# New orders of stages, nine raw weights ahead, the table of tiles at once and 71 tiles, in a two-layer cross-attention and mixture-of-experts kernel

## Chip, cores and metric

The kernel runs on one core of one Trainium2 chip. The metric is the device time in microseconds (us) of one execution; lower is better. The core has five engines with queues of their own: TensorE (PE, matrix products), VectorE (DVE), ScalarE (ACT), GpSimd (POOL) and SyncE (SP, which here issues most DMAs). They run side by side and wait for each other on semaphores only.

## The reference, cut to what matters

`x` is [32, 256, 256] (sequences, tokens, channels), the context is [32, 77, 256].

```python
x = x + tanh(g_xattn[0]) * L0_xattn(layernorm(x), ctx)    # 16 heads, biases, scores scaled by 1/4
x = x + tanh(g_ffn[0])   * L0_ffn(layernorm(x))           # real(ifft(fft(x) @ w)) + bias: one 256 x 256 product
x = x + tanh(g_xattn[1]) * L1_xattn(layernorm(x), ctx)    # 16 heads, relative position bias on the scores
x = x + tanh(g_ffn[1])   * L1_moe(layernorm(x))

def moe(xf):                                              # xf: [8192, 256]
    scores = sigmoid(xf @ gate_w.T)
    sel = top_k(scores + expert_bias, 2)                  # 2 of 8 experts
    for e in range(8):                                    # hidden width 512
        w_t = sum(where(sel == e, scores[sel], 0))
        acc += square(relu((xf * w_t) @ w_up[e].T)) @ w_down[e].T
```

## The kernel before, in words

**First part, attention and gate.** The 32 sequences are worked on as 16 pairs; u = 0 or 1 is the sequence in the pair, l the layer. Each engine has functions for its stages: on PE `keys`, `values`, `queries`, `by_query` (scores with queries in rows, for the maxima), `turn_max`, `by_key` and `by_key_rest` (scores with keys in rows, in three passes of high and low parts), `less_max`, `sums`, `turn` (transposition), `rows_by`, `gate` and `ranks`; on DVE `maxima`, `divide`, `stats`, `norm`, `add_x`, `queries_lo`, `choose`, `best_two`, `columns`, `count_rows`, `places`; on ACT `exp`, `turned`, `queries_hi`, `max_turned`, `weigh`; on POOL `rstd`, `bias_x`, `spread`, `spread_rest`, `weights` and `send`, which scatters the weighed rows by expert into `sorted_rows` in HBM with indirect DMAs; on SP the loads and stores. One list written out by hand, `first_pass`, `one_pass`, `last_pass`, names all stages in one order, and each engine takes from it the stages that it has (`part1_order`, L780). `one_pass` is a hardware loop of 15 passes that works on the end of pair t and the beginning of pair n = t + 1. So the list is each engine's program order; what one engine waits for from another is a semaphore wait inside the stages. On PE, `hold` and `clear` (L1537, L1541) add the wait for the last reader of a PSUM bank.

**Handover.** The 16 raw expert weights (512 KB each, up and down of 8 experts) are loaded into `raw[n % RAWS]`, RAWS = 6 buffers that lie over memory which the first part no longer needs, and split into a high part by ACT (`part_hi`, L1191) and a low part by DVE (`part_lo`, L1447). `raw_early` (L916) loads the first six, `raw_late` (L925) each of the others when the buffer has been split. When the last counts are known (`row_ends`), SP stores zero rows behind each expert's rows (`close`, L931, eight stores). `tile_rows` (L1413) makes the table of tiles on DVE: for each tile of 256 rows the first row and the expert. It is a chain of small instructions in which each waits for the one before (`link`, L1248).

**Second part, tiles.** NT = 72 tiles (64 full ones and up to one more for each of 8 experts; those that aren't needed read idle rows). For each, SP loads `xe`, PE transposes it (`x_turn`), multiplies by the up weights (`up`) and the down weights (`down`) in three passes each, ACT and DVE make the parts between, and POOL adds the rows to the output by two indirect DMAs (`add`, L1087) after `apart` (L1096) has waited for those of the tiles before. SP's first load waits for the table, for all stores of `close` (`ended`) and for all scatters (L942 to L951).

The order's core for what follows, in `one_pass`:

```python
run("rows_by", n, 0, 0)
run("by_key", n, 1, 0)
...
run("turn_max", n, 1, 0)
...
run("less_max", n, 1, 0)
...
run("by_key_rest", n, 1, 0)
run("turn", n, "t1", 0)
```

Of the kernel before, what the change touches and what calls it, by code (L numbers as in the profile page):

```python
# [12 lines left out]
P = 128  # L13
B, T, D = 32, 256, 256
# [22 lines left out]
NT = 2 * TOK // ROWS + E  # L37
# [4 lines left out]
RAWS = 6  # L42
# [43 lines left out]
WQ0, WK0, WO0, WQ1, WK1, WO1, WF, WV0, WV1 = range(9)  # L86
# [3 lines left out]
def build(nc, a, out):  # L90
# [11 lines left out]
    with keep:  # L102
# [29 lines left out]
        tile_no, rows_f, expert_f, past = (sbuf(keep, name, [1, NT]) for name in ("tile_no", "rows_f", "expert_f", "past"))  # L132

# [9 lines left out]
        bias_t_f = sb1("bias_t_f", [P, G, NC, NJ * PK])  # L143

# [22 lines left out]
        x_new = [sb1(f"x_new{u}", [P, NC, D]) for u in range(2)]  # L167
        xs = [sb1(f"xs{u}", [P, NC, D]) for u in range(2)]
        turned_s = [sb1(f"turned_s{u}", [P, NK, T]) for u in range(2)]
# [73 lines left out]
        y = [sb2(f"y{i}", [P, NB, D]) for i in range(RING)]  # L243
        xt_hi = [sb2(f"xt_hi{i}", [P, NK, ROWS], F32R) for i in range(2)]
        xt_lo = [sb2(f"xt_lo{i}", [P, NK, ROWS], F32R) for i in range(2)]
        up_hi = sb2("up_hi", [P, E, NK * HID], F32R)
# [6 lines left out]
        own_hi = [sb2(f"own_hi{i}", [P, NK, HID], F32R) for i in range(2)]  # L253
        own_lo = [sb2(f"own_lo{i}", [P, NK, HID], F32R) for i in range(2)]
        xe = [sb2(f"xe{i}", [P, NB, ROW]) for i in range(RING)]
        ids = [sb2(f"ids{i}", [P, NB], U32) for i in range(RING)]
# [33 lines left out]
        def first_pass(run, n):  # L290
# [28 lines left out]
            run("by_query", n, 1, 0, 1)  # L319
            run("sums", n, 0, 0, 1, 0)  # L320
            run("sums", n, 0, 0, 1, 1)
            run("turned_start", n, 0)
# [3 lines left out]
            run("by_key_rest", n, 1, 0)  # L326
# [3 lines left out]
            run("spread", n, 0, 1)  # L330
            run("rstd", n, 0, 1)
            run("maxima", n, 0, 0, 1)
            run("bias_x", n, 0, 0)
            run("spread_rest", n, 0, 1)
            run("bias_x", n, 0, 1)
            run("spread", n, 1, 0)
            run("spread", n, 1, 1)
            run("rstd", n, 1, 0)
# [4 lines left out]
            run("spread_rest", n, 1, 1)  # L343
            run("rstd", n, 2, 0)
            run("spread_rest", n, 1, 0)
            run("rstd", n, 1, 1)
            run("turn", n, "t1", 0)
            run("less_max", n, 1, 0)
# [5 lines left out]
            run("queries_hi", n, 0, 0, 1)  # L354
            run("queries_lo", n, 1, 0, 0)
            run("maxima", n, 1, 0, 0)
            run("queries_lo", n, 1, 0, 1)
            run("divide", n, 0, 0, 0)
            run("maxima", n, 1, 0, 1)
            run("divide", n, 0, 0, 1)  # L360
# [5 lines left out]
            run("max_turned", n, 0, 0)  # L366
            run("turned_start", n, 1)
            run("exp", n, 0, 0, 0)
            run("stats", n, 2, 0)
            run("exp", n, 0, 0, 1)  # L370
            run("queries_hi", n, 1, 0, 0)
            run("queries_hi", n, 1, 0, 1)
            run("exp_rest", n, 0, 0)
# [5 lines left out]
            run("exp_rest", n, 1, 0)  # L379
            run("norm", n, 2, 0)  # L380
            run("divide", n, 1, 0, 0)
# [10 lines left out]
        def one_pass(run, t, n):  # L392

            run("sums", t, 1, 0, 1, 1)
            run("turn", t, "t2", 0)
            run("query_bias", t, 0, 0)
            run("queries", t, 0, 1)
# [31 lines left out]
            run("by_query", t, 1, 1, 1)  # L429
            run("turned", t, "t1", 1)  # L430
            run("exp_rest", t, 0, 1)
# [22 lines left out]
            run("values", n, 0)  # L454
            run("turn_max", t, 1, 1)
            run("key_bias", t, 1)
# [17 lines left out]
            run("rows_by", t, 2, 1)  # L474
            run("by_key_rest", n, 0, 0)
            run("ranks", t, 0)
# [346 lines left out]
        def _(sp):  # L823
# [92 lines left out]
            def raw_early(t):  # L916
# [5 lines left out]
                for n in range(RAWS):  # L922
                    load_raw(n)
# [892 lines left out]
```

## Time and profile before

| | us |
|---|---|
| median of three runs | 1843.98 |
| lowest and highest | 1839.39, 1844.61 |
| the profiled execution | 1842.13 |
| its span, first to last instruction | 1840.3 |
| busy in it: PE, DVE, ACT, POOL | 1659.8, 1095.0, 760.7, 733.6 |
| mean granted clock of PE, share of full | 0.968 |

The profile is one execution, so parts are counted against its own 1842.13 us, of which 1.8 us lie around the span. Busy time is the union of an engine's instructions; a busy PE can still be slow where its clock is granted at half. Times in rows are us from the span's start.

### The profile page before, as it was taken

Reading aid. Unit: us, or ns where it says so; the run is one execution under the profiler, and the core shown is the slowest. Engines: PE = TensorE matmul, PEld = TensorE weight load, DVE = VectorE, ACT = ScalarE, POOL = GpSimd, SP = SyncE. Lnnn points to the kernel's source line nnn. Section 1 sums busy time; section 2 is a strip of 40 time slices with the busy share of each in tenths; the row PEclk is TensorE's granted clock in tenths of the full one; section 3 lists DMA queues with packets and bytes.
Section 4 is the critical chain, followed back from the end, with each engine's and each line's share of the span. In section 5 each row is a group of like instructions: output and inputs, shape, how many; then the busy total and the mean of one; then the engine's idle time right before and its main releaser. Section 6 shows DMA issues by size and latency. Waiting matters only on the chain.

```text
span 1840.3 us, 42198 instructions
## 1 busy us (share of the span) xinstructions
PE 1659.8 (90%) x14034; PEld 1469.9 (80%) x14035; DVE 1095.0 (60%) x2852; ACT 760.7 (41%) x1330; POOL 733.6 (40%) x1003
## 2 busy tenths in 40 slices
PE   5798999989899898999989899998719999999996
PEld 3687777878777787878778777786619999999996
DVE  2465656656665655666566565665556666666663
ACT  1332333323332332333333233332426777767674
POOL 3133343343343434333343334334123554545454
PEclk9999999989999998999999899998959999999998
DMA  4310101011011111101111010103163555555553
GB/s 117 75 34 24 39 20 45 18 47 33 23 39 26 46 27 30 39 17 39 26 47 33 23 39 20 45 18 101 47 171 70 90 84 83 88 83 86 85 86 46
DMA packets 174253, 96.98 MB, mean 53 GB/s; under 512 B 103057, under 2 KB 167953, under 8 KB 174225
## 3 DMA queue, kind: packets, MB, share of 16 engines
q1 hardware_dynamic: 147344, 60.88, 13.8%
q0 software_dynamic: 26880, 35.73, 11.9%
q8 instruction: 16, 0.26, 0.1%
q14 instruction: 13, 0.10, 0.0%
HBM read 44.77 MB, written 46.76 MB: 50 GB/s over the span
## 4 chain that ended last, share of the span: by engine, by line
PE 58%; issue 17%; POOL 13%; DVE 5%; ACT 3%; DMA 2%; SPq 1%; POOLq 0%; DVEq 0%; ACTq 0%
PE bank L1513 24%; PE scores L1513 11%; POOL sorted_rows L1074 4%; PE bank L1703 4%; PE scores L1703 3%; PE bank L1569 3%; PE scores L1660 3%; POOL rstd L1013 2%; PE scores L1647 2%; POOL x L1022 2%; PE bank L1753 2%; ACT routed L1188 1%; PE scores L1685 1%; DMA out<-y,ids 1%; PE scores L1628 1%
## 5 line engine op out<-in xcount | busy, mean ns | idle before, releaser
L1093 POOL DMA_INDIRECT out<-y,ids x144 | 225.6, 1567 | 261.7 <-ACT y L1224 178.1
L1150 ACT ACTIVATE turned_x<-bank 128x512 f32<-128x512 f32 x160 | 95.6, 597 | 369.6 <-PE bank L1569 369.6
L1346 DVE TENSOR_REDUCE mx<-scores 128x16 f32<-128x1232 f32 x128 | 183.6, 1434 | 70.1 <-PE scores L1628 69.6
L1513 PE MATMUL bank<-w,turned_x 128*128 128x256 f32 x768 | 201.8, 409 | 10.6 <-ACT turned_x L1150 10.5
L1487 DVE SCALAR_TENSOR_TENSOR h<-scores,relu 128x512 f32<-128x512 f32 x144 | 99.6, 692 | 169.6 <-ACT relu L1217 169.2
L1013 POOL TENSOR_TENSOR rstd<-var,half_power 128x2 f32<-128x2 f32 x96 | 67.8, 706 | 318.1 <-DVE var L1302 317.8
L1513 PEld LDWEIGHTS bank<-w,turned_x 128*128 128x128 f32 x768 | 146.7, 201 | 34.3 <-ACT turned_x L1150 12.9
L1074 POOL DMA_INDIRECT sorted_rows<-routed,place x128 | 129.4, 1011 | 110.8 <-ACT routed L1188 43.8
L1513 PE MATMUL bank<-down_hi,ht_hi 128*128 x576 | 168.7, 293 | 1.0 <-ACT y L1224 1.0
L1513 PE MATMUL scores<-xt_hi,own_hi 128*128 128x256 f32 x576 | 164.5, 286 | 3.4 <-DVE xt_lo L1478 3.4
L1513 PE MATMUL scores<-xt_lo,own_hi 128*128 128x256 f32 x576 | 164.3, 285 | 0.0
L1513 PE MATMUL scores<-xt_hi,own_lo 128*128 128x256 f32 x576 | 164.3, 285 | 0.0
L1513 PE MATMUL bank<-down_lo,ht_hi 128*128 x576 | 162.9, 283 | 0.0
L1513 PE MATMUL bank<-down_hi,ht_lo 128*128 x576 | 162.8, 283 | 0.0
L1167 ACT ACTIVATE pr<-scores 128x1024 f32<-128x1024 f32 x128 | 127.2, 1024 | 57.4 <-PE scores L1670 57.2
L1703 PE MATMUL bank<-vb,pr 128*128 128x136 f32 x1024 | 135.1, 283 | 4.9 <-DMA vr<-v_rows 4.9
L1703 PEld LDWEIGHTS bank<-vb,pr 128*128 128x128 f32 x1024 | 128.2, 192 | 8.4 <-DMA vr<-v_rows 5.3
L1703 PE MATMUL scores<-vb,pr 128*128 128x136 f32 x1024 | 133.9, 281 | 0.0
L1161 ACT ACTIVATE neg_mx<-scores 128x256 fp32r<-128x256 f32 x64 | 24.6, 384 | 249.3 <-PE scores L1637 249.3
L1703 PEld LDWEIGHTS scores<-vb,pr 128*128 128x128 f32 x1024 | 124.4, 190 | 1.5
L1328 DVE TENSOR_TENSOR x<-x,bank 128x512 f32<-128x512 f32 x64 | 44.0, 688 | 128.5 <-PE bank L1513 100.1
L1513 PEld LDWEIGHTS scores<-xt_hi,own_hi 128*128 128x128 f32 x576 | 111.7, 194 | 4.0 <-issue 4.0
(204 smaller groups left out, 4115.9 us busy)
## 6 DMA issues: line engine op xcount, KB each, us to landing
xe<-sorted_rows SPq DMA_DIRECT2D x72, 257.0 KB, 2.7
x_new<-x_rows SPq DMA_DIRECT2D x32, 256.0 KB, 2.8
out<-x_end SPq DMA_DIRECT2D x32, 256.0 KB, 2.2
raw<-w_up_t SPq DMA_DIRECT2D x8, 512.0 KB, 6.7
raw<-w_down_t SPq DMA_DIRECT2D x8, 512.0 KB, 7.8
ctx<-ctx_t SPq DMA_DIRECT2D x32, 77.0 KB
vb<-v_rows SPq DMA_DIRECT2D x64, 38.5 KB
sorted_rows<-zero_rows SPq DMA_DIRECT2D x9, 257.0 KB, 8.2
```

Source lines behind the costliest of these rows:

```text
L1013: pool.tensor_tensor(rstd[u][:], var[u][:], half_power[:], ALU.pow).then_inc(sem(f"rstd_ready{u}"), 1)
L1074: pool.indirect_dma_start(out=sorted_rows, out_offset=bass.IndirectOffsetOnAxis(ap=place[u][:, j, c:c + 1], axis=0), in_=routed[u][:, j, c ...
L1093: pool.indirect_dma_start(out=acc, out_offset=bass.IndirectOffsetOnAxis(ap=ids[j % RING][:, b:b + 1], axis=0), in_=y[j % RING][:, b], in_o ...
L1150: act.activation(turned_x[u][:].rearrange("p k t -> p (k t)"), bankA[:], ACT.Copy).then_inc(sem(f"t_ready{u}"), 1)
L1167: act.activation(pr[u][:, 2 * n:2 * n + 2].rearrange("p j g t -> p (j g t)"), sc[:, 2 * n:2 * n + 2, :].rearrange("p b n -> p (b n)"), ACT ...
L1328: dve.tensor_tensor((x_end if s == 2 else x)[u][:].rearrange("p c d -> p (c d)"), x[u][:].rearrange("p c d -> p (c d)"), bankB[:], ALU.add ...
L1346: dve.tensor_reduce(mx[u][:, g, :, 0:2 * NC], sc[:, 0:NJ, 0:NC * PK].rearrange("p j (h s) -> p j h s", s=S), AX.X, ALU.max).then_inc(sem(f ...
L1487: dve.scalar_tensor_tensor(out=h[b][:], in0=sc[:, NB * (j % 2) + b, :], scalar=0.0, in1=relu[b][:], op0=ALU.max, op1=ALU.mult)\
L1513: last = pe.matmul(dst, w_, m, start=n == 0, stop=n == len(pairs) - 1)
L1569: last = pe.transpose(bankA[:, k * T + c * P:k * T + (c + 1) * P], rows[:, c, k * P:(k + 1) * P], ident[:])
L1660: pe.matmul(sc[:, j, g * T:(g + 1) * T], k_, q_, start=l == 0 and g == 0 and n == 0, stop=False)
L1703: pe.matmul(o[:, g * GV:(g + 1) * GV], pr[u][:, j, g, part], vb[:, l, u, first:first + GV], start=g == 0 and j == 0, stop=False)
```

## The change

- The lists of all three passes are set anew. In `one_pass`, on PE: `queries` ahead of `query_bias`, `key_bias` ahead of `turn_max` for (t, 1), `ranks` ahead of `by_key_rest`, `turn_max` ahead of `by_key` for (n, 1). On POOL: `spread(n, 0, 0)` ahead of `bias_x(n, 0, 0)`. On DVE, ACT and SP: pairs of the same kind side by side, and some stages one or two places later or earlier.
- RAWS is 9: nine raw weights are loaded in `raw_early` (the last three after further waits), and `x_new`, `xs` and `turned_s` move in memory so that the nine buffers lie over what is free. The second part's tiles move accordingly; SP waits for nine `part_lo`, ACT for twelve, before they touch that memory.
- In the last pass `raw_late` 9 and 10 stand before the first `close`; `store_x(t, 1)` comes sooner; `weigh(t, 1, 0)` stands before `part_hi` 9; `count_rows`, `stats` and `places` stand before `part_lo` 1 and 2.
- `tile_rows` keeps only the counts for each expert and comes right after `row_ends`; the table itself is made in `tile_table_of` for all experts at once.
- NT is 71.

```diff
-NT = 2 * TOK // ROWS + E
+NT = 2 * TOK // ROWS + E - 1
-RAWS = 6
+RAWS = 9
+RAWS_FIRST = 6
-WQ0, WK0, WO0, WQ1, WK1, WO1, WF, WV0, WV1 = range(9)
+WQ0, WK0, WO0, WQ1, WK1, WF, WV0, WV1, WO1 = range(9)
...
@@ one_pass @@
             run("turn", t, "t2", 0)
+            run("queries", t, 0, 1)
             run("query_bias", t, 0, 0)
-            run("queries", t, 0, 1)
...
+            run("key_bias", t, 1)
             run("turn_max", t, 1, 1)
-            run("key_bias", t, 1)
...
+            run("ranks", t, 0)
             run("by_key_rest", n, 0, 0)
-            run("ranks", t, 0)
...
+            run("spread", n, 0, 0)
             run("bias_x", n, 0, 0)
-            run("spread", n, 0, 0)
...
+            run("turn_max", n, 1, 0)
             run("by_key", n, 1, 0)
+            run("stats", n, 0, 1)
             run("stats", t, 3, 0)
             run("value_rows", n, 0)
-            run("stats", n, 0, 1)
-            run("queries_lo", n, 0, 0, 0)
             run("maxima", n, 0, 0, 0)
             run("norm", t, 3, 0)
             run("divide", t, 1, 1, 0)
             run("maxima", n, 0, 0, 1)
-            run("turn_max", n, 1, 0)
-            run("queries_lo", n, 0, 0, 1)
+            run("queries_lo", n, 0, 0, 0)
             run("divide", t, 1, 1, 1)
+            run("queries_lo", n, 0, 0, 1)
...
+            run("queries_lo", n, 1, 0, 1)
             run("maxima", n, 1, 0, 0)
-            run("queries_lo", n, 1, 0, 1)
...
+            run("exp", n, 1, 0, 1)
             run("turned", n, "t1", 0)
-            run("exp", n, 1, 0, 1)
             run("exp_rest", n, 1, 0)
+            run("turned", n, "t2", 0)
             run("weigh", t, 1, 0)
-            run("turned", n, "t2", 0)
             run("weigh", t, 1, 1)
             run("load_x", n, 0)
+            run("load_x", n, 1)
             run("loads", n)
             run("values_out", t, 1)
-            run("load_x", n, 1)
             run("divide", n, 1, 0, 0)
             run("norm", n, 2, 0)
+            run("divide", n, 1, 0, 1)
             run("places", t, 1)
-            run("divide", n, 1, 0, 1)
@@ last_pass @@
-            run("raw_early", t)
+            run("raw_early", t, 0)
...
+            run("raw_early", t, 8)
...
-            run("raw_late", t, 6)
-            run("raw_late", t, 7)
-            run("raw_late", t, 8)
+            run("raw_late", t, 9)
             run("store_x", t, 0)
             run("row_ends", t)
+            run("tile_rows", t)
             run("places", t, 1)
...
-            run("raw_late", t, 9)
...
+            run("raw_late", t, 10)
             run("close", t, 0)
-            run("raw_late", t, 10)
             run("close", t, 1)
             run("raw_late", t, 11)
+            run("raw_late", t, 12)
             run("close", t, 2)
+            run("store_x", t, 1)
             run("close", t, 3)
...
             run("part_lo", t, 12)
-            run("store_x", t, 1)
-            run("raw_late", t, 15)
-            run("tile_rows", t)
+            run("tile_table_of", t)
             run("part_lo", t, 13)
@@ tile_rows @@
-                after(dve.tensor_scalar(rows_f[:], tile_no[:], float(ROWS), None, ALU.mult))
-                after(dve.tensor_scalar(expert_f[:], tile_no[:], until[0:1, 0:1], None, ALU.is_ge))
-                for e in range(1, E):
-                    after(dve.tensor_scalar(past[:], tile_no[:], until[0:1, e - 1:e], None, ALU.is_ge))
-                    after(dve.scalar_tensor_tensor(out=rows_f[:], in0=past[:], scalar=step_of[0:1, e - 1:e], in1=rows_f[:],
-                                                   op0=ALU.mult, op1=ALU.add))
-                    if e > 1:
-                        after(dve.tensor_tensor(expert_f[:], expert_f[:], past[:], ALU.add))
...
+            def tile_table_of(t):
+                after = link
+                after(dve.tensor_tensor(past_each[:], tile_no[:, None, :].to_broadcast([1, E - 1, NT]),
+                                        until[0:1, 0:E - 1, None].to_broadcast([1, E - 1, NT]), ALU.is_ge))
+                after(dve.tensor_reduce(expert_f[:], past_each[:].rearrange("p e n -> p n e"), AX.X, ALU.add))
+                dve.tensor_copy(tile_table[:, NT:2 * NT], expert_f[:])
+                after(dve.tensor_tensor(past_each[:], past_each[:], step_of[0:1, 0:E - 1, None].to_broadcast([1, E - 1, NT]), ALU.mult))
+                after(dve.tensor_reduce(rows_f[:], past_each[:].rearrange("p e n -> p n e"), AX.X, ALU.add))
...
+                dve.tensor_scalar(tile_table[:, 2 * NT + 1:3 * NT], past[:, 1:NT], float(NB * 16), None, ALU.mult).then_inc(sem("table_ready"), 1)
```

## Rows read from the trace of the kernel before

**Rows 1.** The page: PE's granted clock in 40 slices, in tenths.
```profile
PEclk9999999989999998999999899998959999999998
```

**Rows 2.** Windows: stretch, its length, then each engine's busy time; clock, DMA share, GB/s.
```profile
367.94:450.60 82.66, 77.64 (x643) 65.43 (x642) 48.90 (x142) 26.50 (x50) 30.89 (x52) 0.94 0.13 31
1163.76:1242.02 78.26, 73.03 (x643) 61.98 (x642) 48.91 (x142) 26.49 (x50) 30.86 (x52) 1.00 0.13 33
380.00:387.00 7.00, 7.00 (x36) 5.81 (x40) 3.16 (x12) 0.78 (x2) 0.00 (x0) 0.51 0.11 37
```

**Rows 3.** PE's timeline in one pass: start, duration in us, then the wait before.
```profile
1174.23 0.46 PE L1628 MATMUL scores<-kb_hi,q_hi 32*128 32x154 f32 x8 [0.63 <-DVE mx L1346]
1175.78 0.66 PE L1569 MATMUL bank<-ident,xn 128*128 128x128 f32 x4 [1.09 <-DVE xn L1356]
...
1177.12 2.00 PE L1513 MATMUL bank<-w,turned_x 128*128 128x256 f32 x8
...
1180.88 0.67 PE L1670 MATMUL scores<-neg_mx,expand 32*128 32x128 f32 x16 [0.47 <-ACT neg_mx L1161]
...
1182.96 0.66 PE L1569 MATMUL bank<-ident,xn 128*128 128x128 f32 x4 [0.20 <-DVE xn L1318]
...
1184.31 1.99 PE L1513 MATMUL bank<-w,turned_x 128*128 128x256 f32 x8 [0.55 <-ACT turned_x L1150]
...
1216.71 0.66 PE L1569 MATMUL bank<-ident,xs 128*128 128x128 f32 x4
```

**Rows 4.** DVE's timeline at the handover.
```profile
1357.10 0.18 DVE L1416 CAST tile_no<-tile_table 1x72 f32<-1x72 int32 x1
...
1368.14 0.18 DVE L1445 CAST tile_table<-expert_f 1x72 int32<-1x72 f32 x1
...
1370.52 1.21 DVE L1450 TENSOR_TENSOR down_lo<-raw,down_hi 128x1024 fp32r<-128x1024 f32 x1
```

**Rows 5.** SP's timeline at the handover.
```profile
1353.06 3.27 SPq L936 DMA_DIRECT2D sorted_rows<-zero_rows  x3
1369.29 15.61 SPq L960 DMA_DIRECT2D xe<-sorted_rows  x5
```

**Rows 6.** PE's timeline, the first product of the tiles.
```profile
1374.99 0.55 PE L1513 MATMUL scores<-xt_hi,own_hi 128*128 128x256 f32 x1 [1.75 <-DVE xt_lo L1478]
```

**Rows 7.** Windows of the handover and of the tiles.
```profile
1340.00:1362.00 22.00, 0.00 (x0) 0.00 (x0) 9.18 (x28) 6.11 (x6) 6.32 (x6) 0.50 1.03 276
1362.00:1364.00 2.00, 0.00 (x0) 0.00 (x0) 1.75 (x8) 0.23 (x1) 0.00 (x0) 0.50 0.18 44
1372.15:1812.36 440.21, 436.80 (x3644) 436.22 (x3645) 273.20 (x494) 305.11 (x491) 213.40 (x137) 0.99 0.53 83
```

**Rows 8.** POOL's timeline, the first scatter of tiles 70 and 71.
```profile
1825.24 1.56 POOL L1093 DMA_INDIRECT out<-y,ids  x1 [3.08 <-DMA out<-y,ids]
...
1831.77 1.56 POOL L1093 DMA_INDIRECT out<-y,ids  x1 [3.11 <-DMA out<-y,ids]
```

**Rows 9.** DVE's timeline in the same pass as rows 3.
```profile
1164.01 0.17 DVE L1392 TENSOR_TENSOR place_e<-bank,run 128x16 f32<-128x16 f32 x1 [0.41 <-PE bank L1727]
...
1165.43 0.17 DVE L1406 CAST place<-place_f 128x4 uint32<-128x4 f32 x1
...
1169.59 2.76 DVE L1318 TENSOR_SCALAR xr<-x_end,mv,rstd 128x256 f32<-128x256 f32 x2 [1.85 <-POOL rstd L1013]
...
1214.24 0.73 DVE L1309 TENSOR_SCALAR xs<-x_new,mv,rstd 128x256 f32<-128x256 f32 x2
```

**Rows 10.** POOL's timeline in that pass.
```profile
1166.46 1.05 POOL L1074 DMA_INDIRECT sorted_rows<-routed,place  x1 [2.89 <-ACT routed L1188]
...
1168.82 0.73 POOL L1013 TENSOR_TENSOR rstd<-var,half_power 128x2 f32<-128x2 f32 x1
...
1221.22 0.70 POOL L1034 TENSOR_TENSOR kb_hi<-k_hi,masks 128x308 fp32r<-128x308 f32 x1
```

**Rows 11.** ACT's timeline in that pass.
```profile
1164.45 1.69 ACT L1188 ACTIVATE routed<-xr,weight 128x256 f32<-128x256 f32 x4
```

More of the change, by code:

```diff
@@ L143, in build @@
         bias_t_f = sb1("bias_t_f", [P, G, NC, NJ * PK])
+        x_new = [sb1(f"x_new{u}", [P, NC, D]) for u in range(2)]
+        xs = [sb1(f"xs{u}", [P, NC, D]) for u in range(2)]
+        turned_s = [sb1(f"turned_s{u}", [P, NK, T]) for u in range(2)]
         vb = sb1("vb", [P, 2, 2, G * VG])
@@ L242, in build @@
         h = [sb2(f"h{b}", [P, HID]) for b in range(NB)]
-        y = [sb2(f"y{i}", [P, NB, D]) for i in range(RING)]
+        own_first = sb2("own_hi0", [P, NK, HID], F32R)
         xt_hi = [sb2(f"xt_hi{i}", [P, NK, ROWS], F32R) for i in range(2)]
         xt_lo = [sb2(f"xt_lo{i}", [P, NK, ROWS], F32R) for i in range(2)]
+        y = [sb2(f"y{i}", [P, NB, D]) for i in range(RING)]
+        xe = [sb2(f"xe{i}", [P, NB, ROW]) for i in range(RING)]
+        ids = [sb2(f"ids{i}", [P, NB], U32) for i in range(RING)]
         up_hi = sb2("up_hi", [P, E, NK * HID], F32R)
@@ L330, in first_pass @@
             run("spread", n, 0, 1)
+            run("maxima", n, 0, 0, 1)
+            run("bias_x", n, 0, 1)
             run("rstd", n, 0, 1)
-            run("maxima", n, 0, 0, 1)
-            run("bias_x", n, 0, 0)
             run("spread_rest", n, 0, 1)
-            run("bias_x", n, 0, 1)
             run("spread", n, 1, 0)
             run("spread", n, 1, 1)
+            run("bias_x", n, 0, 0)
             run("rstd", n, 1, 0)
@@ L342, in first_pass @@
             run("value_rows", n, 1)
-            run("spread_rest", n, 1, 1)
             run("rstd", n, 2, 0)
             run("spread_rest", n, 1, 0)
+            run("spread_rest", n, 1, 1)
             run("rstd", n, 1, 1)
+            run("less_max", n, 1, 0)
+            run("by_key_rest", n, 1, 0)
             run("turn", n, "t1", 0)
-            run("less_max", n, 1, 0)
             run("rows_by", n, 1, 0)
@@ L354, in first_pass @@
             run("queries_hi", n, 0, 0, 1)
+            run("maxima", n, 1, 0, 0)
             run("queries_lo", n, 1, 0, 0)
-            run("maxima", n, 1, 0, 0)
             run("queries_lo", n, 1, 0, 1)
             run("divide", n, 0, 0, 0)
+            run("divide", n, 0, 0, 1)
             run("maxima", n, 1, 0, 1)
-            run("divide", n, 0, 0, 1)
             run("add_x", n, 0, 0)
@@ L379, in first_pass @@
             run("exp_rest", n, 1, 0)
+            run("divide", n, 1, 0, 0)
             run("norm", n, 2, 0)
-            run("divide", n, 1, 0, 0)
             run("bias", n)
@@ L563, in one_pass @@
             run("sums", n, 1, 0, 0, 1)
+            run("exp", t, 1, 1, 1)
             run("queries_hi", n, 0, 0, 0)
-            run("exp", t, 1, 1, 1)
             run("queries_hi", n, 0, 0, 1)
@@ L619, in last_pass @@
             run("key_bias", t, 0)
+            run("turn_max", t, 0, 1)
             run("by_key", t, 0, 1)
-            run("turn_max", t, 0, 1)
             run("turn", t, "t1", 1)
@@ L650, in last_pass @@
             run("key_bias", t, 1)
+            run("divide", t, 0, 1, 0)
             run("maxima", t, 1, 1, 0)
+            run("maxima", t, 1, 1, 1)
             run("queries_lo", t, 1, 1, 0)
-            run("maxima", t, 1, 1, 1)
-            run("divide", t, 0, 1, 0)
             run("exp", t, 0, 1, 0)
@@ L951, in _ @@
             sp.wait_ge(sem("ended"), 16 * (E + 1))
+            sp.wait_ge(sem("part_lo"), RAWS)
             def load(k, i):
@@ L1236, in _ @@
             act.wait_ge(sem("part_hi"), 2 * E)
+            act.wait_ge(sem("part_lo"), RAWS + 3)
             act.wait_ge(sem("table_ready"), 1)
@@ L1270, in _ @@
             dve.wait_ge(sem("consts"), 12)
+            link(dve.tensor_copy(tile_no[:], tile_table[:, 0:NT]))
             def bias(first):
@@ L1465, in _ @@
                 "best_two": best_two, "columns": columns, "count_rows": count_rows, "places": places, "row_ends": row_ends,
-                "tile_rows": tile_rows, "part_lo": part_lo,
+                "tile_rows": tile_rows, "tile_table_of": tile_table_of, "part_lo": part_lo,
             }, loop)
```

68 lines of the change are left out of this document (36 added, 32 removed).

## The prediction

> **What bounds the kernel now.** The page comes first: the line of TensorE's (PE's) granted clock [rows 1] is at or near full speed except in a few slices and in slices 30 and 31 of 40, where the first part hands over to the second. So there are three things to cost: the fifteen passes of the first part's loop, the handover, and the tiles.
>
> Second, the windows, cut where the product of `ranks` starts in successive passes (for u = 0). An ordinary pass takes 78.26 us with PE busy for 73.03 us at full clock; one of the others takes 82.66 us at a mean of 0.94 [rows 2]. Of the fourteen full passes between these starts three are of the long kind, ten are ordinary, and the first took 81.36 us. In the long one the clock is at half (1.2 instead of 2.4 GHz) for the stretch from 380 to 387 us [rows 2], right after the two waits that [rows 3] show at the same place of a later, ordinary pass: 0.63 us for `maxima` and 1.09 us for `divide`, 1.72 us together. A long pass costs 4.4 us more.
>
> Third, PE's timeline in an ordinary pass [rows 3]. The waits of this stretch are 0.63, 1.09, 0.47, 0.20 and 0.55 us. The reader is to see what each waits for: three of them (`xn` of `divide`, `xn` of `norm`, `turned_x`) end chains through VectorE (DVE), GpSimd (POOL) and ScalarE (ACT), which PE's order can't shorten; only the 0.47 us for `neg_mx` comes from the order in which PE asked for the turned maxima.
>
> Fourth, the handover. DVE makes the table of tiles from 1357.10 to 1368.32 us, then splits 13 to 15 until 1371.7 us [rows 4]. SP may load the first `xe` only after the table: it issues at 1369.29 us [rows 5], and the first product of the tiles starts at 1374.99 us [rows 6]. Meanwhile the DMA engines are saturated from 1340 to 1362 us (share 1.03, 276 GB/s) and nearly done in the two us after, so that I take 1364.0 us for their end [rows 7]; the last three `close` stores are issued at 1353.06 us [rows 5].
>
> Fifth, the end: the last two tiles' scatters start 6.53 us apart, each waiting for the DMA of the one before [rows 8]. Between the first and the last transposition of `xe` lie 71 tiles in 440.21 us [rows 7], 6.20 us each on PE, so at the very end the scatter chain is the slower one.
>
> **The change, part by part.**
>
> One tile less. The bound 2·8192/256 + 7 = 71 is enough, since 8 experts waste less than a tile each. At the end the scatter of tile 71 disappears, whose start was 6.53 us after that of tile 70 [rows 8]: -6.5 us. Bounds: PE's 6.2 us if the chain of scatters were short of slack, 6.6 us with the row's rounding.
>
> The table. `tile_rows` keeps some 15 linked instructions of 0.17 us (with the link about 3 us) and goes to just after `row_ends`; `tile_table_of` has 12 instructions. Eight are on 71 elements or fewer and cost what such ones do now, 0.18 us for the first and the last of the old table [rows 4], about 0.25 us with the link. Four are on 7 x 71 = 497 elements of one partition. The nearest row for these is the two halves of a normalisation, 2 x 256 elements a partition in 0.73 us [rows 9]; I take 0.65 us each. Sum 8 x 0.25 + 4 x 0.65 = 4.6 us, bounds 3 us (all twelve at 0.25 us) and 9 us (a strided read at half that speed or less). In place of 11.2 us on the path there are 4.6 us, and they now stand before the landing of the last weights and not after it: cover is the DMA stretch of [rows 7]. If the cover were gone they would cost 4.6 us. The 3 us in front of `places` for the last pair delay its scatters (`send`), which queue on POOL, and the `close` stores don't wait for them. They have until the drain's end, so they cost nothing.
>
> Nine raw weights early. Raws 6 to 8 are loaded with the first six, at a time when nothing waits for DMA. `raw_late` now starts at 9, and with 9 and 10 ahead of the first `close` only 11 to 15 are issued after `ends_ready`, five where there were six. One raw is 0.524 MB; at the 276 GB/s of [rows 7] that is 1.9 us. The queue drains at 1364.0 - 1.9 = 1362.1 us. The last raw stands before the last three `close` stores, so it is split on DVE by about then too. Now SP's wait on `ended` comes last and not the table. From the table's end to the issue of the load were 1369.29 - 1368.32 = 0.97 us [rows 4, 5], so the load goes at 1363.1 us, 6.2 us sooner, and what follows it (2.7 us of landing, transposition, two copies, 1374.99 - 1369.29 = 5.70 us in all [rows 5, 6]) is unchanged: -6.2 us. Bounds: -4.3 us if the drain is no shorter; -11 us if only DVE's chain counts, since that loses the whole table. I take 6.2 because the DMA rows are of this very stretch.
>
> A wait for nine (`part_lo`) is added to SP, and one for twelve to ACT; both counts are reached before the last weights and cost nothing.
>
> Orders in the loop. PE: `turn_max` before `by_key` for (n, 1) takes away the 0.47 us wait [rows 3]. But the turn of `t1` behind it waits for `xn`, which comes 3.84 us after the end of `rows_by` (1177.12 + 2.00 to 1182.96) whatever PE does in between; its wait of 0.20 us becomes about 0.7 to 1.0 us. Gain 0, bound -0.2. `queries` before `query_bias` exchanges one filler between two waits: 0. `key_bias` before `turn_max` for (t, 1): PE had no wait there, 0, bounds ±0.1. `ranks` before `by_key_rest` gives DVE its input over 1 us sooner. `place_e` waited 0.41 us for it and `place` ended at 1165.60 [rows 9]; the POOL scatter that needs it began at 1166.46 us, then `rstd` at 1168.82 [rows 10], `xr` at 1169.59 [rows 9], `maxima`, and the 0.63 and 1.09 us waits of PE. With the 0.4 us gone the scatter waits for ACT's first two scalings instead: these start at 1164.45 and the four take 1.69 us [rows 11], so two are done by about 1165.35. That gives 0.25 us, less 0.07 us for `by_key_rest` starting later. I take -0.2 us a pass, 15 passes: -3 us; bounds 0 and -6 us (0.4 us a pass).
>
> POOL: `spread(n, 0, 0)` no longer queues behind `bias_x`, so its pair, at 1221.22 [rows 10], moves to about 1213.9 us, beside DVE's `norm_start` at 1214.24 [rows 9]. The row for two such engines side by side is bad: the pair of `xr` takes 2.76 us beside POOL's back-to-back work, the same kind of pair 0.73 us at 1214.24 [rows 9]. Even 1 us late `xs` is ready at 1216.0, before PE turns it at 1216.71 [rows 3]. So 0, bound +0.3 us a pass. The Trainium skill (page "SBUF — State Buffer", section "SBUF: two separate sides") has a rule for it: VectorE in a two-port mode and GpSimd take one port pair by an exclusive lock for the whole instruction. The trace agrees with its 2.76 us; by the rule `xs` would wait for at most the two `spread` instructions, and the sum stays.
>
> The other moves on DVE, ACT and SP (`queries_lo` behind `maxima`, `exp` pairs together, `places` and `weigh` later, `load_x(n, 1)` sooner) shift work inside waits of their own engines by 0.4 to 1.5 us. `places` for u = 1 makes POOL's scatters 1.5 us later, and the `rstd` behind them has 2 us of room: 0. The first and last pass: 0, bounds ±1 us.
>
> Sum: -6.5 - 6.2 - 3 = -15.7 us. The profiled execution took 1842.13 us (span 1840.3), 1.85 us below the median of 1843.98, and the three runs spread over 5.2 us, about one long pass. From the median: 1828 us.
>
> **The rivals.** (A) The long passes vanish. Their two waits come to 1.54 instead of 1.72 us, with PE's low clock after 1.72 us in only one pass of four; a little less idle may keep it from falling. Three long passes at 4.4 us: -13.2 us more, 1815 us. For it: the low clock in the loop starts at this place. Against: it takes a small difference to decide.
> (B) The low clock moves to the turn of `t1`. The 0.47 us saved there joins the 0.20 and 0.55 us waits [rows 3] to some 1.3 to 1.6 us close together, and more passes are long. Three more give +13.2: 1841 us, no change. This is also the rival on the other side: from eight long passes of fifteen instead of three (+22 us) the kernel is slower, 1850 us. The Trainium skill's page "TensorE: Matmul & The Clock Gate", section "HAM oscillation — how this bites in real kernels", tells of loops whose recurring waits bring the low clock back each time; the long passes here agree.
> (C) The handover gives little: SP's closes and weights keep their place, the scatters that now come 2 to 3 us later fall into the drain behind the raws, and it ends no sooner than 1364 us or up to 2 us later, for a gain of 2 to 4 us. 1831 us.
> (D) A new wait in the loop of 0.5 us a pass, from `spread` against DVE or `less_max` behind the later `turn_max(t, 1)`: +7.5 us, 1836 us.
>
> **How the numbers follow.** Within 0.3% (5.5 us) a measurement of this kernel can't be told from no change. Chances: the forecast 0.42 (its own range 1822 to 1834); A 0.23; B 0.15, of which 0.05 beyond the turn to slower; C 0.10; D 0.10. The range takes in A and D and part of B: 1811 to 1839 us. Faster by over 0.3%: forecast, A, C, most of D and a little of B, 0.85. Within: 0.10. Slower: 0.05.
>
> **What would show it.** In the profile after: 71 tiles; `tile_table_of` of about 4.6 us that ends before the DMA goes quiet; SP's first load of `xe` released by the `close` stores, some 6 us sooner against the last `by_key_rest`; a pass of about 78.1 us with no wait for `neg_mx` and a longer one for `xn` of `norm`. The prediction is wrong if the number of long passes changes by more than one, if an ordinary pass is longer than 78.3 us, or if DVE's table still ends after the drain.

## The result, and the profile after

The changed kernel takes 1834.89 us (median of 19 runs, 1827.56 to 1842.4), the one before 1843.98 us in the same comparison (19 runs, 1837.93 to 1850.84). The ratio is 0.9958, 95% interval 0.9944 to 0.9972, which is -7.7 us; the two medians lie 9.1 us apart. The forecast was 1828 us. The time lies in the range of 1811 to 1839 us and is faster by over 0.3%, but only about half of the gain of 15.7 us came.

The two profiled executions show where it went. I cut them where PE's product of `ranks` starts (u = 0) in the first and in the last pass. Before, the stretch between these took 1192.2 us and what follows 518.1 us; after, 1201.0 and 505.0 us. So the end gained 13.1 us (forecast 12.7), and the loop, which was to gain 3 us, lost 8.8; the stretch ahead of the first `ranks` became 1.8 us longer (130.1 and 131.9 us). The profiled pair thus differs by only 2.4 us (1842.13 and 1839.72 us): the profiled execution of the changed kernel took 4.8 us more than the median. At some 2.1 us a low pass over a clean one (15 x 77.99 = 1169.9 us against 1201.0), an execution of median length has about two low passes fewer than the fifteen shown below; that is an estimate. Medians over many executions say the same as the profiles with smaller numbers (below).

**The loop.** The page's line of the granted clock looks better than [rows 1], which has some slices at 8: here 9 stands in all slices of the loop. But 9 is 0.9 or more, so a small loss in every slice doesn't show.

```profile
PEclk9899999999999999999999999999959999999998
```

The windows of two successive passes and of seven us in the first of them (columns as in [rows 2]):

```profile
613.20:693.65 80.45, 75.74 (x641) 64.38 (x640) 49.14 (x142) 26.83 (x52) 30.94 (x53) 0.96 0.13 32
693.65:772.88 79.23, 74.19 (x641) 62.95 (x640) 49.16 (x142) 26.82 (x52) 30.94 (x53) 0.98 0.13 33
626.20:633.00 6.80, 6.80 (x34) 5.64 (x38) 3.30 (x12) 1.17 (x3) 0.00 (x0) 0.52 0.25 24
```

Before, ten of the fourteen full passes had the clock at 1.00 and took 78.26 us. In this execution of the changed kernel no pass has: all fifteen contain one stretch at the lower level (1.2 GHz), of 6.8 us from 13.0 to 13.3 us after `ranks`, or of 3.4 us from 14.1 to 14.8 us after it (the last has 6.8 us from 14.3). They take 80.4 to 81.1 or 79.2 to 79.7 us (the last 79.1). PE's timeline of the second pass, whose low stretch begins at 708.4 us:

```profile
705.38 0.46 PE L1647 MATMUL scores<-kb_hi,q_hi 32*128 32x154 f32 x8 [0.83 <-DVE mx L1366]
706.54 0.65 PE L1588 MATMUL bank<-ident,xn 128*128 128x128 f32 x4 [0.70 <-DVE xn L1376]
...
707.88 3.25 PE L1532 MATMUL bank<-w,turned_x 128*128 128x256 f32 x8
710.93 0.63 PE L1656 MATMUL scores<-ident,mx 128*128 128x128 f32 x2
...
712.46 0.57 PE L1689 MATMUL scores<-neg_mx,expand 32*128 32x128 f32 x16
...
714.95 0.66 PE L1588 MATMUL bank<-ident,xn 128*128 128x128 f32 x4 [0.70 <-DVE xn L1338]
...
716.29 1.99 PE L1532 MATMUL bank<-w,turned_x 128*128 128x256 f32 x8 [0.55 <-ACT turned_x L1168]
...
724.05 1.99 PE L1532 MATMUL bank<-turned_x,w 128*128 128x256 f32 x8 [0.69 <-ACT turned_x L1168]
...
728.71 0.68 PE L1634 MATMUL scores<-bias_t,ident_b 128*128 128x308 bf16 x4 [1.05 <-issue]
```

Against [rows 3], `turn_max` (L1656) stands ahead of `by_key`, and `less_max` waits no longer. `rows_by` takes 3.25 us for its eight products instead of 2.00: the clock falls in it. Each of the waits in these rows is 1.1 us or less. What precedes the fall are the same two waits as before, for `maxima` and `divide`, 0.83 + 0.70 us here against 0.63 + 1.09 in [rows 3]. Their sum became smaller and the clock falls more often.

**The handover.** SP's, DVE's and PE's timelines, and one piece of the chain that ended last:

```profile
1359.69 4.56 SPq L953 DMA_DIRECT2D sorted_rows<-zero_rows  x3
1374.56 1.64 SPq L978 DMA_DIRECT2D xe<-sorted_rows  x2
```

```profile
1360.13 0.66 DVE L1451 TENSOR_TENSOR past_each<-tile_no,until 1x497 f32<-1x497 f32 x1
1360.82 1.03 DVE L1453 TENSOR_REDUCE expert_f<-past_each 1x71 f32<-1x497 f32 x1
...
1365.03 0.18 DVE L1464 TENSOR_SCALAR tile_table<-past 1x70 int32<-1x70 f32 x1
```

```profile
1380.08 0.55 PE L1532 MATMUL scores<-xt_hi,own_hi 128*128 128x256 f32 x1 [1.50 <-DVE xt_lo L1497]
```

```profile
1362.81 10.80 DMA sorted_rows<-zero_rows
```

The table takes 5.1 us, from 1360.13 to 1365.2. It is long done when the last zero row lands, 10.8 us after its issue, at 1373.6 us. That store releases the first load of `xe`. Windows of this stretch show DMA at 0.96 from 1362 to 1372 us and 0.07 behind it, where [rows 7] had the drain end about 1364 us in another count of time:

```profile
1362.00:1372.00 10.00, 0.00 (x0) 0.00 (x0) 5.46 (x12) 3.03 (x3) 0.00 (x0) 0.50 0.96 259
1372.00:1374.50 2.50, 0.00 (x0) 0.00 (x0) 1.27 (x2) 1.33 (x3) 0.00 (x0) 0.50 0.07 16
```

From the last `ranks` for u = 0 (1322.28 us before, 1332.95 after) to SP's issue the time was 47.0 us and is 41.6 us.

**The end.** POOL's timeline, first scatter of tiles 69 and 70, the last two of 71 counted from 0, 6.48 us apart, as [rows 8]:

```profile
1823.02 1.56 POOL L1111 DMA_INDIRECT out<-y,ids  x1 [3.09 <-DMA out<-y,ids]
...
1829.50 1.56 POOL L1111 DMA_INDIRECT out<-y,ids  x1 [3.06 <-DMA out<-y,ids]
```

### The profile page after: what moved, and what is told of

It is laid out like the page before. It is cut to its first block, busy times and chain, and to the rows that moved or that the text cites. A ratio compares the mean times of both kernels' runs of the same rounds, so it can differ in the third digit from the quotient of the medians.

```text
span 1837.9 us, 42008 instructions
## 1 busy us (share of the span) xinstructions
PE 1663.4 (91%) x13982; PEld 1475.1 (80%) x13983; DVE 1094.0 (60%) x2827; ACT 761.4 (41%) x1323; POOL 730.9 (40%) x1001
## 3 DMA queue, kind: packets, MB, share of 16 engines
q1 hardware_dynamic: 147072, 60.62, 13.6%
## 4 chain that ended last, share of the span: by engine, by line
PE 63%; issue 15%; POOL 11%; ACT 5%; DMA 2%; DVE 2%; SPq 1%; POOLq 0%; ACTq 0%; DVEq 0%
PE bank L1532 25%; PE scores L1532 11%; PE bank L1722 5%; PE scores L1722 5%; POOL sorted_rows L1092 4%; PE bank L1588 3%; ACT routed L1206 3%; PE scores L1679 2%; POOL rstd L1031 2%; PE scores L1666 2%; PE bank L1772 2%; PE scores L1704 1%; PE scores L1726 1%; PE bank L1726 1%; POOL kb_hi L1052 1%
## 5 line engine op out<-in xcount | busy, mean ns | idle before, releaser
L1532 PE MATMUL bank<-w,turned_x 128*128 128x256 f32 x768 | 217.2, 432 | 11.1 <-ACT turned_x L1168 11.0
L1532 PEld LDWEIGHTS bank<-w,turned_x 128*128 128x128 f32 x768 | 155.8, 213 | 38.1 <-ACT turned_x L1168 13.6
```

What stands on the lines that cost most here:

```text
L1532: last = pe.matmul(dst, w_, m, start=n == 0, stop=n == len(pairs) - 1)
```

## The experiments

Three series of 4 to 12 executions a kernel, each compared with 20 to 28 executions of the kernel before in its series (medians 1843.8, 1842.8 and 1843.1 us). "Low in" counts the passes of the one profiled execution, of fifteen, that contain a stretch at 1.2 GHz; "clean" is the length of one without; "loop" and "end" are the two stretches of the profiled execution named above. The medians span more executions than the counts: turn_max_ahead_alone was profiled at 1833.87 us, 4.7 us below its median, maxima_and_divide_sooner at 1817.93 us, 3.8 us above.

| kernel | median us | ratio (95%) | low in | clean | loop | end |
|---|---|---|---|---|---|---|
| before (first and last pass among the low) | 1843.98 | 1 | 5 | 78.26 | 1192.2 | 518.1 |
| changed | 1834.89 | 0.9958 (0.9944 to 0.9972) | 15 | - | 1201.0 | 505.0 |
| old_loop_order | 1830.25 | 0.9928 (0.9906 to 0.9949) | 5 | 78.22 | 1192.7 | 505.5 |
| new_loop_order_alone | 1850.38 | 1.0036 (1.0022 to 1.005) | 13 | 77.99 | 1196.7 | 519.0 |
| one_tile_less_alone | 1839.14 | 0.9971 (0.9956 to 0.9986) | 6 | 78.26 | 1196.7 | 511.8 |
| old_pe_order_in_loop | 1834.46 | 0.9958 (0.9943 to 0.9973) | 6 | 78.14 | 1193.6 | 505.1 |
| turn_max_back | 1835.7 | 0.9964 (0.995 to 0.9977) | 12 | 77.99 | 1196.9 | 504.8 |
| ranks_back | 1837.61 | 0.9974 (0.9957 to 0.9992) | 13 | 78.15 | 1199.8 | 505.5 |
| queries_and_key_bias_back | 1847.31 | 1.0023 (1.001 to 1.0036) | 10 | 77.99 | 1208.5 | 505.2 |
| queries_ahead_alone | 1842.18 | 0.9993 (0.998 to 1.0006) | 14 | 78.28 | 1203.9 | 504.8 |
| turn_max_ahead_alone | 1838.61 | 0.9974 (0.9959 to 0.9988) | 7 | 78.23 | 1196.0 | 504.8 |
| maxima_and_divide_sooner | 1814.16 | 0.9841 (0.9828 to 0.9854) | 9 | 77.70 | 1178.5 | 505.7 |
| sooner_with_queries_and_ranks | 1806.33 | 0.9825 (0.9803 to 0.9847) | 4 | 77.57 | 1168.4 | 506.0 |
| after_with_maxima_sooner | 1815.66 | 0.9854 (0.9838 to 0.987) | 11 | 77.43 | 1178.8 | 505.7 |

**old_loop_order** takes `first_pass` and `one_pass` of the kernel before on all engines and leaves the rest as changed.

> The changed kernel with the first pass and the loop's pass in the old order on all engines; the handover, the memory, the nine raw weights and the 71 tiles stay new. Theory L (the loop's new order costs time, because PE's clock now falls in every pass; handover and tile give 13 us): passes of 78.3 us with some three of 82.7 again, the end as in the changed kernel, so 1844 - 13 = 1831 us, ratio to before 0.993. Theory V (the loop's order is indifferent over many executions and the profiled pair only caught different draws of the clock; the handover and the tile give about 9 us): 1835 us, ratio 0.995, the same as the changed kernel.

**new_loop_order_alone** is the opposite: the kernel before with only the changed `one_pass`.

> The kernel before with nothing changed but the order in the loop's pass, on all engines. Theory L: the clock falls to half once in each pass, passes of 79.6 to 80.7 us, the loop some 4 to 9 us longer: 1848 to 1853 us. Theory V: 1844 us within 2. My prediction said 1841 for this part.

Theory L holds in both. The handover with the tile is worth 13.3 us by the ratio, and 4.6 us by the medians (5.6 by the ratios, whose intervals just overlap) are lost again in the changed kernel; alone the loop's order costs 6.6 us, with an interval from 4.1 to 9.2. The counts aren't those of one odd execution: the mean granted clock was 0.967 to 0.969 in the five executions of old_loop_order, and 0.957 to 0.966 in the nineteen of the changed kernel. Two passes of new_loop_order_alone show both sides, in windows:

```profile
852.67:930.66 77.99, 72.57 (x642) 61.87 (x640) 49.13 (x142) 26.80 (x52) 30.92 (x53) 1.00 0.13 33
1008.65:1089.12 80.47, 75.73 (x641) 64.33 (x640) 49.11 (x142) 26.79 (x52) 30.92 (x53) 0.96 0.13 32
```

The new order is quicker while the clock stays up: 77.99 us against 78.26, 0.27 us a pass where I had forecast 0.2. PE's low clock costs 2.5 us in the other kind.

**one_tile_less_alone**:

```diff
-NT = 2 * TOK // ROWS + E
+NT = 2 * TOK // ROWS + E - 1
```

> The kernel before with 71 tiles in place of 72 and nothing else. The forecast's term: one scatter less at the end, 6.5 us: 1837.5 us, ratio 0.9965. Rival (the tile is worth less, since the scatters' chain has slack that PE's products fill): 4 us or less, 1840 us.

The end is 6.3 us shorter in the profile (518.1 to 511.8), the ratio gives 5.3 us, and its interval reaches from 2.6 to 8.1. The forecast's 6.5 stands.

**old_pe_order_in_loop** leaves the other engines' new orders (PE has four moves in the pass, not the six of the expectation):

```diff
-            run("queries", t, 0, 1)
             run("query_bias", t, 0, 0)
+            run("queries", t, 0, 1)
...
-            run("key_bias", t, 1)
             run("turn_max", t, 1, 1)
+            run("key_bias", t, 1)
...
-            run("ranks", t, 0)
             run("by_key_rest", n, 0, 0)
+            run("ranks", t, 0)
...
-            run("turn_max", n, 1, 0)
             run("by_key", n, 1, 0)
+            run("turn_max", n, 1, 0)
```

> The changed kernel with PE's order in the loop's pass as before (all six moves of PE undone) and the other engines' orders new. If PE's own moves bring the half clock into each pass: most passes have it no more, passes of about 78.3 us, the loop 4 to 9 us shorter than the changed kernel's, 1826 to 1831 us. If the other engines' moves bring it (queries_lo behind maxima makes the chain to the queries and to the turn later): passes of 79.6 to 80.7 us stay and the time is 1835 us.

The pattern of before is back: five low passes of 82.6 to 82.9 us and the last one, instead of fifteen of 79.1 to 81.1. So in the profiles it is PE's own moves that bring the half clock into every pass, and without them the loop is 7.4 us shorter (1193.6 against 1201.0). By the medians it is no gain (1834.5 against 1834.9 us): a low pass is now dearer, and the profile of the changed kernel was one of its longer executions. My expectation of 1826 to 1831 us missed that. It also takes 4.2 us more than old_loop_order, which differs in the other engines' orders and in the first pass, though its clean passes are shorter; the runs don't show why.

**turn_max_back, ranks_back, queries_and_key_bias_back** each undo one part of that diff.

> The changed kernel with turn_max for (n, 1) back behind by_key in the loop's pass, all else as changed. Theory T (this move brings the half clock into each pass: with it the small transposed products of turn_max stand closer behind the waits for maxima and divide, and the wait for xn of norm grows from 0.2 to about 1.0 us): most passes take about 78.0 us with three to five long ones, the loop some 5 to 8 us shorter in the profile than the changed kernel's 1201 us, 1831 us or less. Theory Q (queries ahead of query_bias, or ranks, brings it): no change from the changed kernel's 1835 us, passes of 79.6 to 80.7 us.

> The changed kernel with ranks for (t, 0) back behind by_key_rest. The forecast's term: this move alone gave 0.2 us a pass, by its input for DVE's places. So a pass without the half clock 0.2 us longer, 1835 + 3 = 1838 us if the clock behaves as before. If this move brings the half clock into each pass (its wait pair 0.82 and 0.70 us lies closer together than 0.63 and 1.09): fewer passes with it, 1831 us.

> The changed kernel with query_bias back ahead of queries for (t, 0) and turn_max back ahead of key_bias for (t, 1). Theory T: no change of the clock's pattern, 1835 us within 2. Theory Q: the wait of 0.69 us in front of queries becomes 0.16 and 0.56 again with work between, and most passes keep the full clock: 1831 us or less.

Theory T falls as the sole cause: with `turn_max` back 12 of 15 passes are still low and the time is the same. `ranks` back makes a clean pass 0.16 us longer (78.15 against 77.99), the forecast's term; the time is 2.7 us longer, within the intervals. The third is the surprise. It is 12 us slower than the changed kernel and slower than before, though fewer passes are low. Nine of its ten low passes take 82.0 to 82.6 us, because each has a second stretch, of 3.4 us from 37 us after `ranks`.

**queries_ahead_alone** and **turn_max_ahead_alone** start from old_loop_order and make one move.

```diff
+            run("queries", t, 0, 1)
             run("query_bias", t, 0, 0)
-            run("queries", t, 0, 1)
```

```diff
+            run("turn_max", n, 1, 0)
             run("by_key", n, 1, 0)
-            run("turn_max", n, 1, 0)
```

> As old_loop_order (1830 us), with one move of PE in the loop's pass: queries for (t, 0) ahead of query_bias. In old_loop_order a long pass had two stretches at half clock, the second of 3.4 us from 36 us after ranks, behind PE's waits of 0.16, 0.56 and 1.05 us. Theory S (this move takes the second stretch away, but a pass then ends 1.6 us sooner and the next one meets the first stretch again): long passes of some 80.9 us without the second stretch, more of them than four, time within 4 us of 1830. Rival (the move alone is harmless and only removes the second stretch): four or five passes of 80.9 us, 1824 us. Rival to both (it changes nothing, long passes of 82.7 us): 1830 us.

> As old_loop_order (1830 us), with one move of PE in the loop's pass: turn_max for (n, 1) ahead of by_key. The prediction's step: gain 0, the wait for neg_mx goes, the wait for xn of norm grows from 0.2 to some 0.8 us, passes of 78.25 us. If the move brings the half clock more often by the joined waits: more than six long passes, 1838 us or more. If it is harmless as turn_max_back (1835.7 against 1834.9 us) suggests: 1830 us.

Windows of old_loop_order: a clean pass, a low one, and its two low stretches:

```profile
765.74:843.96 78.22, 73.04 (x643) 61.95 (x642) 48.84 (x142) 26.53 (x50) 30.89 (x52) 1.00 0.13 33
922.20:1004.79 82.59, 77.57 (x643) 65.37 (x641) 48.87 (x142) 26.54 (x50) 30.88 (x52) 0.94 0.13 31
934.40:941.00 6.60, 6.60 (x32) 5.41 (x34) 2.83 (x11) 0.78 (x2) 0.00 (x0) 0.50 0.14 40
958.30:961.50 3.20, 3.20 (x16) 2.22 (x14) 1.71 (x2) 0.00 (x0) 2.47 (x4) 0.50 0.23 82
```

The same four of queries_ahead_alone:

```profile
534.99:613.26 78.27, 73.03 (x643) 61.96 (x641) 48.83 (x142) 26.53 (x50) 30.85 (x52) 1.00 0.13 33
694.37:775.32 80.95, 75.86 (x643) 64.22 (x642) 48.80 (x142) 26.53 (x50) 30.84 (x52) 0.96 0.13 32
707.20:713.80 6.60, 6.60 (x40) 5.16 (x39) 3.17 (x14) 0.62 (x2) 0.00 (x0) 0.50 0.14 40
730.90:734.10 3.20, 3.20 (x23) 2.69 (x20) 2.36 (x3) 0.39 (x1) 1.95 (x2) 1.00 0.23 82
```

The first stretch is the same in both; the second, 36 us after `ranks`, is at full clock in the new order. Such a low pass takes 1.6 us less. A clean pass is as long as before (78.27, 78.22), so the waits are only exchanged: 0.69 and 1.10 us for 0.16, 0.56 and 1.06. And yet the kernel loses 12 us against old_loop_order, since 14 passes are low instead of 5 (five of them with a first stretch of 3.4 us only, 79.7 to 79.9 us). Theory S holds in its first half; its allowance of 4 us was far too small. `turn_max` alone makes a clean pass neither longer nor shorter, as forecast, and puts 7 passes low instead of 5. By the medians it costs 8 us, by the profiled executions 3.2 (1833.87 against 1830.69 us), so in most executions more passes are low than in the profiled one.

**maxima_and_divide_sooner** asks whether the waits that stand ahead of the fall are needed at all. DVE's timeline of old_loop_order there:

```profile
452.20 0.17 DVE L1322 TENSOR_SCALAR var<-mv 128x2 f32<-128x2 f32 x1
454.22 2.74 DVE L1338 TENSOR_SCALAR xr<-x_end,mv,rstd 128x256 f32<-128x256 f32 x2 [1.85 <-POOL rstd L1031]
456.88 0.47 DVE L1359 SCALAR_TENSOR_TENSOR q_lo<-bank,bq,q_hi 128x256 fp32r<-128x256 f32 x1
457.27 1.43 DVE L1366 TENSOR_REDUCE mx<-scores 128x16 f32<-128x1232 f32 x1
458.62 0.47 DVE L1359 SCALAR_TENSOR_TENSOR q_lo<-bank,bq,q_hi 128x256 fp32r<-128x256 f32 x1
...
459.91 0.42 DVE L1376 TENSOR_TENSOR xn<-scores,rden 128x256 f32<-128x256 f32 x1
```

DVE idles 1.85 us for POOL's `rstd`, then takes 2.74 us for the pair of `xr`, and only then comes to what PE waits for. The edit, in `one_pass` on DVE:

```diff
+            run("maxima", n, 1, 0, 0)
             run("norm", t, 3, 1)
-            run("queries_lo", n, 1, 0, 0)
-            run("maxima", n, 1, 0, 0)
-            run("queries_lo", n, 1, 0, 1)
             run("divide", n, 0, 0, 0)
             run("divide", n, 0, 0, 1)
+            run("queries_lo", n, 1, 0, 0)
+            run("queries_lo", n, 1, 0, 1)
             run("maxima", n, 1, 0, 1)
```

> As old_loop_order, and in the loop's pass DVE takes maxima (n, 1, 0, 0) ahead of norm (t, 3, 1), and both divides of (n, 0) ahead of the two queries_lo of (n, 1). DVE stands idle for 1.85 us in front of norm (it waits for rstd on POOL) while the scores that maxima reads are ready within it, and the second xr of norm takes 2.0 us beside POOL's work. If DVE's order sets PE's waits of 0.6 and 1.1 us: the first goes, the second shrinks to some 0.5, a pass takes 1.2 to 1.6 us less, and with these waits the half clock goes too (theory W: the waits bring the clock down): 1830 - 20 - 10 = 1800 us. If the chain goes on through rstd and turn t3 instead (xr later by 1 us, PE waits for it): same as old_loop_order, 1830 us.

PE's two waits in old_loop_order, and DVE's and PE's timelines with the edit:

```profile
458.84 0.46 PE L1647 MATMUL scores<-kb_hi,q_hi 32*128 32x154 f32 x8 [0.61 <-DVE mx L1366]
460.39 0.66 PE L1588 MATMUL bank<-ident,xn 128*128 128x128 f32 x4 [1.09 <-DVE xn L1376]
```

```profile
611.11 1.44 DVE L1366 TENSOR_REDUCE mx<-scores 128x16 f32<-128x1232 f32 x1 [2.95 <-PE scores L1647]
612.47 1.58 DVE L1338 TENSOR_SCALAR xr<-x_end,mv,rstd 128x256 f32<-128x256 f32 x2
...
614.87 0.43 DVE L1376 TENSOR_TENSOR xn<-scores,rden 128x256 f32<-128x256 f32 x1
615.21 0.87 DVE L1359 SCALAR_TENSOR_TENSOR q_lo<-bank,bq,q_hi 128x256 fp32r<-128x256 f32 x2
```

```profile
614.10 0.66 PE L1588 MATMUL bank<-ident,xr 128*128 128x128 f32 x4 [0.52 <-DVE xr L1338]
614.69 0.46 PE L1647 MATMUL scores<-kb_hi,q_hi 32*128 32x154 f32 x8
615.54 0.63 PE L1588 MATMUL bank<-ident,xn 128*128 128x128 f32 x4 [0.39 <-ACT turned_x L1168]
```

A low and a clean pass of it, in windows:

```profile
524.91:604.18 79.27, 74.75 (x644) 62.90 (x642) 47.61 (x142) 26.53 (x50) 30.89 (x52) 0.98 0.14 32
604.18:681.88 77.70, 73.15 (x644) 61.93 (x642) 47.64 (x142) 26.52 (x50) 30.89 (x52) 1.00 0.14 33
```

The waits of 0.61 and 1.09 us became 0.52 and 0.39. A clean pass takes 77.70 us. That is 0.52 us less, not the 1.2 to 1.6 I expected, because PE now waits for `xr`. But the stretch behind `divide` is gone from fourteen passes. Only the last pass has it, where the handover begins and PE's first wait is 2.36 us. What is left is a stretch of 3.4 us from 32.4 to 32.9 us after `ranks` in eight passes, behind the waits of 0.16, 0.56 and 1.05 us, at 1.57 us each. In all it is 16 us less than old_loop_order, of which the shorter clean pass makes about 7.8 us (15 x 0.52) and the clock the rest.

**sooner_with_queries_and_ranks** adds to it the two moves of PE that a clean pass or a second stretch gains by; **after_with_maxima_sooner** puts the same DVE edit on the changed kernel with all its moves.

```diff
+            run("queries", t, 0, 1)
             run("query_bias", t, 0, 0)
-            run("queries", t, 0, 1)
...
+            run("ranks", t, 0)
             run("by_key_rest", n, 0, 0)
-            run("ranks", t, 0)
```

> As maxima_and_divide_sooner (1814 us), with queries for (t, 0) ahead of query_bias and ranks for (t, 0) ahead of by_key_rest. There every second pass had one stretch of 3.4 us at half clock from 32.5 us after ranks, behind the waits of 0.16, 0.56 and 1.05 us, at 1.57 us each. If queries ahead takes that stretch away as it took the second stretch of the long passes: all passes 77.6 us, 7 x 1.57 = 11 us less, 1803 us. If it comes back elsewhere: 1814 us. Ranks ahead: 0 to 0.2 us a pass, since xr of norm, and through it POOL's rstd, now sets PE's wait for turn t3.

> The changed kernel, all its orders new, and in the loop's pass DVE takes maxima (n, 1, 0, 0) ahead of norm (t, 3, 1) and both divides of (n, 0) ahead of the two queries_lo of (n, 1). Theory W (the waits of 0.82 and 0.70 us for maxima and divide are what brings the half clock into each pass): it goes from nearly all passes, passes of 77.4 us, 15 x 0.6 + 15 x 2.1 us less than the changed kernel's 1835 us: 1795 us. If the new PE order brings the half clock by the wait for xn of norm and queries instead: passes keep one stretch, 1820 us.

PE's timeline in one of the first's low passes, and in one of the second's:

```profile
605.77 0.65 PE L1588 MATMUL bank<-ident,xr 128*128 128x128 f32 x4 [0.33 <-DVE xr L1338]
...
607.21 0.63 PE L1588 MATMUL bank<-ident,xn 128*128 128x128 f32 x4 [0.39 <-ACT turned_x L1168]
...
608.52 3.47 PE L1532 MATMUL bank<-w,turned_x 128*128 128x256 f32 x8
```

```profile
465.16 0.66 PE L1588 MATMUL bank<-ident,xn 128*128 128x128 f32 x4 [1.21 <-DVE xn L1338]
...
466.50 3.54 PE L1532 MATMUL bank<-w,turned_x 128*128 128x256 f32 x8 [0.55 <-ACT turned_x L1168]
```

The first has four low passes of fifteen (two and the last behind `divide`, one 34.5 us after `ranks`) and the lowest median of all: 1806.3 us, 1.75% under the kernel before (95%: 1.5 to 2.0) and 1.6% under the changed one by the medians. Its five executions lie from 1805.5 to 1817.0 us, so its lead over maxima_and_divide_sooner (1.59%, 1.5 to 1.7) isn't clear of noise. The second misses its 1795 us by 20: eleven passes are still low, now at two places: behind `divide` (from 13.6 to 13.8 us after `ranks`), and in five passes from 21.1 to 22.1 us, at the turn of `t1`, where PE waits 1.2 us for `xn` and 0.55 for `turned_x`. Besides the other engines' orders and `key_bias`, the two kernels differ in `turn_max`: with it ahead of `by_key` the wait for `xn` is 0.9 to 1.2 us, without 0.31. In all fourteen profiles a low stretch begins at that place only with `turn_max` ahead.

## Why the prediction was half right

**Right.** The tile: -6.5 forecast, 6.3 us in the profile of one_tile_less_alone. The handover: -6.2 forecast; from the last `ranks` for u = 0 to the first product of the tiles it took 52.7 us before and 47.1 after, -5.6, and between one_tile_less_alone and old_loop_order the end is 6.3 us shorter. Its mechanism is as told: the table is hidden behind the DMA drain (5.1 us where I summed 4.6; the two reductions take 1.03 us each, not 0.65), and the last `close` store, not the table, releases the load. Rival C, the handover that gives little, is out, and so is D: no new wait makes a clean pass longer (77.99 us). `ranks` gave 0.16 us a pass in place of 0.2, `turn_max` and `queries` nothing in a clean pass; as forecast the wait for `neg_mx` went and that for `xn` of `norm` grew, to 1.10 us in turn_max_ahead_alone, where I had written 0.7 to 1.0. The other engines' moves gave about 0.1 us (78.14 in old_pe_order_in_loop against 78.22).

**Wrong.** The step that failed is "Orders in the loop": it costed each move in an ordinary pass and took the number of long passes as given, three. The term for a change of that number stands in the sum at nothing, and it was the larger one. `queries` before `query_bias`, which "exchanges one filler between two waits: 0", does just that, and costs 12 us alone (1842.2 against 1830.3 us), since low passes go from 5 to 14. In place of -3 us the loop's order gives +4.6 us (changed against old_loop_order, medians) to +6.6 us (alone). That the time still lies in the stated range is owed to the tile and the handover.

Rival B had the direction and its condition ("the number of long passes changes by more than one"), with a chance of 0.15. It had neither place nor cause right. In the changed kernel's profile the clock falls where it fell before, never at the turn of `t1`. There it fell in one pass each of new_loop_order_alone, ranks_back and turn_max_ahead_alone, and in five once the waits ahead of it were shortened. It also held a low pass at 4.4 us, while the move of `queries` takes the second stretch away, so that the low passes of the changed kernel cost 1.1 to 3.1 us each over the clean 77.99. Rival A argued that less waiting at that place would keep the clock up. In the changed kernel it is 1.53 against 1.72 us and the clock falls more; with 0.91 us in maxima_and_divide_sooner it falls there in the last pass alone, and with 0.72 us in sooner_with_queries_and_ranks in two and the last. Less waiting helped where the cut was large, but the sum of the two waits doesn't settle it.

The Trainium skill (page "TensorE: Matmul & The Clock Gate", section "HAM oscillation — how this bites in real kernels") tells of a loop in which a recurring DMA wait, longer than the work between two of them, brings the low clock back in every turn. The profile of the changed kernel has it in 15 of 15 turns, but behind waits of at most 1.1 us in the pass shown, with PE busy for 74 of 79 us. Nor does recurrence alone bring it: in the profile before, the two waits recur in every pass and the clock falls behind them in the first, the last and every fourth between, which is less than the prediction's "the long passes here agree". The measurement decides.

**Open.** The runs don't show why the same waits to within 0.02 us bring the clock down in one pass and not in the next. It looks regular and not like chance: before, the passes of 82.66 us start at 367.94, 685.38 and 1002.82 us, each four passes after the one before; in maxima_and_divide_sooner every second pass is low. With PE's old order two or three clean passes mostly follow one of 82.6 us; with the changed order, after a pass of 79 to 81 us, the next is nearly always low. The moves change how late the next pass comes to the place after the last low stretch; that this is the cause is argued from the counts, not shown. No run varied the length of a pass alone.

## What to carry to other kernels

Where the granted clock is below 1 in some turns of a loop, count those turns and price them as a term of their own: an edit that left a clean turn as it was (78.27 against 78.22 us) cost 12 us by their number. What helped was to shorten the wait ahead of the fall, by taking on DVE first what PE waits for: 16 us less on the old loop order, 19 on the changed one; moving `queries` or `turn_max` alone on PE made it worse. Look for an engine that idles for a late input while the input of its next instruction is there.

## What the runs showed that I had not expected

- Half clock behind waits of 0.83 and 0.70 us that end 1.16 us apart, in a pass of which PE is busy for 94%; in two passes of sooner_with_queries_and_ranks behind 0.33 and 0.39 us.
- The pair of `xr` on DVE took 2.74 us when its second instruction (2.03 us) ran beside two of POOL, of 0.74 and 1.26 us, and 1.58 us when it started as that POOL addition of 1.26 us ended.
- A store of 257 KB took 10.8 us to land behind raw weights in the queue, against some 2.8 us for the load of `xe` of the same size after the drain.
